# A chunked state recurrence by transition matrices: one solve for all chunks with two right sides

### What does this kernel compute?

```python
h = relu(conv(x) + b_k)                        # 8 taps, 128 -> 64
x1 = layernorm(h); delta = shift(x1) - x1      # six mixes r, w, k, v, a, g
kk = normalised(k * k_k); decay = exp(w)       # per token and channel
def step(S, ...):                              # S is 64 x 64, 248 steps
    sa = S @ -kk_t
    S = S * dec_t + outer(sa, kk_t * a_t) + outer(v_t, k_t)
    o_t = S @ r_t
h = h + (groupnorm(o) + bonus * v) * g @ W_o
xn = layernorm(h); w = top-2 softmax of 8 router logits
h = h + sum_e w_e * (gelu(xn @ W1[e] + b1[e]) @ W2[e] + b2[e])
```

### Which lines change?

The right sides of all chunks are built without the state (`rows_in`), and the inverse is applied to two right sides at once, these rows and the decayed removal keys (`solve_rows`, 128 columns). From the second come, for each chunk, a matrix that carries the state to the next chunk and a matrix that reads it (`transitions`); a chunk's state is then one product with the state before (`chunk_state`), and all chunks are read at the end. The removal keys are turned as a third "hat". The last level of the inverse is laid out by odd and even chunks. Norms and router use 128x64 blocks in place of pairs of 64x64. The Gelu table is seated between two levels of quad 0's inverse, the wait of the second `up` on the router is dropped, and the orders of all engines are rearranged (not shown: the third hat comes after `level_t(0, 2)`; `rows_in(0)` before `level_y(0, 4)`; `solve_rows`, `written_values`, `transitions`, `written_rows` and the two `chunk_state` of quad 0 between levels 1 and 2 of quad 1; `read_values`, `read_rows` and `read_states` after them). The removed functions of the recurrence are those printed above, and their lines are left out here.

```diff
+            t.rows_in = late.rearrange("p k n -> p (k n)").rearrange("p (a c k t) -> p a c k t", a=2, c=NCH, k=4)
+            t.RR, t.hats = t.rows_in[:, :, :, 0::2, :], t.rows_in[:, :, :, 1::2, :]
+            t.x_sum, t.h_pre = late[:, 2, :].rearrange("p (s n) -> p s n", s=QUAD), late[:, 3, 0:2 * T].rearrange("p (r n) -> p r n", r=2)
+            t.r_in = early[:, 0:2, :].rearrange("p b (m k t) -> p (b m) k t", m=4, k=2)
+            t.uw = early[:, 2:4, :]
+            t.reads = early[:, 4, 0:2 * 3 * D].rearrange("p (b c t) -> p b c t", b=2, c=3)
+            t.GT = early[:, 5, 0:4 * D].rearrange("p (b c d) -> p b c d", b=2, c=2)
...
-                    for a, b in CROSS:
-                        last = mm(bank(q, a)[dup[b], c:c + 1], Q[q].kk2[dup[a], chunk_b(c, b)], half_ones[dup[a], a:a + 1], start=True, stop=True)
+                    for b in range(2):
+                        last = mm(bank(q, 0)[dup[b], 2 * c:2 * c + 2], Q[q].kk2[:, chunk_b(c, b)], half_ones, start=True, stop=True)
...
-                turn(q, 3, (Q[q].bt, Q[q].kt)[k], "hats_turned")
+                if k < 2:
+                    turn(q, 3, (Q[q].bt, Q[q].kt)[k], "hats_turned")
+                else:
+                    turn(q, 3, Q[q].ar[:, 0, :], "hats_turned")
...
+                    for j in range(2):
                         for b in range(2):
-                            for a in range(2):
-                                last = mm(bank(q, 2)[dup[a], chunk_b(c, b)], t.Y[dup[a], c, b, :], t.XT[dup[a], c, b, :],
+                            for k, odd in CROSS:
+                                c, m = 2 * j + odd, 2 * j + b
+                                last = mm(bank(q, 2 + k)[dup[odd], m * HALF:(m + 1) * HALF], t.Y[dup[k], c, b, :], t.XT[dup[k], c, b, :],
...
+            def rows_in(q):
+                pe.wait_ge(S[q]["v_act"], nth(q, "v_act"))
+                pe.wait_ge(S[q]["y_ready"], nth(q, "y_ready", LEVELS - 1))
+                for j in range(2):
+                    for a in range(2):
+                        for odd, b in CROSS:
+                            c, at = 2 * j + odd, NCH * HALF + (2 * j + a) * D
+                            last = mm(bank(q, b)[dup[odd], at:at + D], Q[q].NA[dup[b], a, c, 1, :], value(q, c, a, b), start=True, stop=True)
+                last.then_inc(S[q]["r_done"], 1)
+            def solve_rows(q):
+                t = Q[q]
+                pe.wait_ge(S[q]["r_ready"], nth(q, "r_ready"))
+                pe.wait_ge(S[q]["hats_ready"], nth(q, "hats_ready"))
+                pe.wait_ge(S[q]["z_ready"], nth(q, "z_ready"))
+                for j in range(2):
+                    for a in range(2):
+                        for odd, b in CROSS:
+                            k, m = a ^ b, 2 * j + b
+                            last = mm(bank(q, 2 + odd)[dup[b], (2 * j + a) * P:(2 * j + a + 1) * P],
+                                      t.aT[dup[odd], (4 * k + m) * HALF:(4 * k + m + 1) * HALF],
+                                      t.r_in[dup[odd], 4 * b + 2 * j + a, :, :].rearrange("p k t -> p (k t)"), start=True, stop=True)
+                last.then_inc(S[q]["uw_done"], 1)
+            def solved(q, a, b, c, k):
+                at = (2 * (c // 2) + a) * P + k * D
+                return Q[q].uw[dup[b], c % 2, at:at + D]
+            def written_values(q):
+                pe.wait_ge(S[q]["r_ready"], nth(q, "r_ready"))
+                pe.wait_ge(S[q]["hats_ready"], nth(q, "hats_ready"))
+                for c in range(NCH - 1):
+                    for a, b in CROSS:
+                        mm(bank(q, b)[dup[a], c * D:(c + 1) * D], Q[q].hats[dup[b], a, c, 1, :], value(q, c, a, b), start=c == 0,
+                           stop=False, skip_group_check=True)
+            def transitions(q):
+                t = Q[q]
+                pe.wait_ge(S[q]["uw_even"], nth(q, "uw_even"))
+                pe.wait_ge(S[q]["uw_odd"], nth(q, "uw_odd"))
+                for c in range(1, NCH):
+                    n = 2 if c < NCH - 1 else 1
+                    for a, b in CROSS:
+                        last = mm(bank(q, 2 + b)[dup[a], (c - 1) * P:(c - 1) * P + n * D], solved(q, a, b, c, 1),
+                                  t.rows_in[dup[b], a, c, 0:n, :].rearrange("p k t -> p (k t)"), start=True, stop=True)
+                last.then_inc(S[q]["qg_done"], 1)
+            def written_rows(q):
+                pe.wait_ge(S[q]["uw_even"], nth(q, "uw_even"))
+                pe.wait_ge(S[q]["uw_odd"], nth(q, "uw_odd"))
+                for c in range(NCH - 1):
+                    for a, b in CROSS:
+                        last = mm(bank(q, b)[dup[a], c * D:(c + 1) * D], Q[q].hats[dup[b], a, c, 0, :], solved(q, a, b, c, 0), start=False,
+                                  stop=c == 0, skip_group_check=True)
+                last.then_inc(S[q]["st_done"], 1)
+            def chunk_state(q, c):
+                t = Q[q]
+                pe.wait_ge(S[q]["gt_ready"], nth(q, "gt_ready"))
                 pe.wait_ge(S[q]["st_ready"], nth(q, "st_ready", 2 * c - 1))
                 for b in range(2):
                     for a in range(2):
+                        last = mm(bank(q, b)[dup[a], c * D:(c + 1) * D], t.GT[dup[a], b, c - 1, :], t.states[dup[a], c - 1, b, :], start=False,
+                                  stop=True, skip_group_check=True)
+                last.then_inc(S[q]["st_done"], 1)
+            def read_values(q):
+                t = Q[q]
+                pe.wait_ge(S[q]["read_ready"], nth(q, "read_ready"))
+                for c in range(NCH):
+                    for a in range(2):
+                        for b in range(2):
+                            mm(bank(q, 2 + a)[dup[b], c * D:(c + 1) * D], t.RR[dup[b], a, c, 1, :], value(q, c, a, b), start=c == 0,
+                               stop=False, skip_group_check=True)
+            def read_rows(q):
+                t = Q[q]
+                pe.wait_ge(S[q]["read_ready"], nth(q, "read_ready"))
+                for c in range(NCH):
+                    for a in range(2):
+                        for b in range(2):
+                            last = mm(bank(q, 2 + a)[dup[b], c * D:(c + 1) * D], t.RR[dup[b], a, c, 0, :], solved(q, a, b, c, 0), start=False,
+                                      stop=c == 0, skip_group_check=True)
+                last.then_inc(S[q]["o_part"], 1)
+            def read_states(q):
+                t = Q[q]
+                pe.wait_ge(S[q]["o_part"], nth(q, "o_part"))
+                pe.wait_ge(S[q]["read_ready"], nth(q, "read_ready"))
+                pe.wait_ge(S[q]["st_ready"], nth(q, "st_ready"))
+                for c in range(1, NCH):
                     for a, b in CROSS:
+                        last = mm(bank(q, 2 + a)[dup[b], c * D:(c + 1) * D], t.reads[dup[a], b, c - 1, :], t.states[dup[a], c - 1, b, :],
                                   start=False, stop=True, skip_group_check=True)
                 last.then_inc(S[q]["o_done"], 1)
...
-                    for a, b in CROSS:
-                        last = mm(bank(q, 2 + a)[dup[b], c * EXPERTS:(c + 1) * EXPERTS], Q[q].xnT[dup[a], chunk_b(c, b)],
-                                  w_router[dup[a], EXPERTS * a:EXPERTS * (a + 1)], start=True, stop=True)
+                    for b in range(2):
+                        last = mm(bank(q, 2)[dup[b], 2 * c * EXPERTS:2 * (c + 1) * EXPERTS], Q[q].xnT[:, chunk_b(c, b)], w_router, start=True, stop=True)
...
-                    if e == 1:
-                        pe.wait_ge(S[q]["top"], 1)
...
-                copy((Q[q].bh_tm, Q[q].kh_tm)[k], bank(q, 3)).then_inc(S[q]["hats_ready"], 1)
+                to, at = ((Q[q].hats[:, :, :, k, :], rows(bank(q, 3))) if k < 2 else
+                          (Q[q].r_in[:, :, 1, :], bank(q, 3).rearrange("p (m t) -> p m t", t=D)))
+                copy(to, at).then_inc(S[q]["hats_ready"], 1)
...
-            def move_r(q, c):
-                act.wait_ge(S[q]["r_done"], nth(q, "r_done", c + 1))
-                copy(Q[q].r_sb[:], pair(q, 0, 0, D)).then_inc(S[q]["r_ready"], 1)
+            def move_r(q):
+                act.wait_ge(S[q]["r_done"], nth(q, "r_done"))
+                act.wait_ge(S[q]["y_ready"], nth(q, "y_ready"))
+                copy(Q[q].r_in[:, :, 0, :].rearrange("p (b m) t -> p b m t", b=2),
+                     pair(q, 0, NCH * HALF, NCH * D).rearrange("p b (m t) -> p b m t", t=D)).then_inc(S[q]["r_ready"], 1)
+
+            def move_even(q):
+                act.wait_ge(S[q]["uw_done"], nth(q, "uw_done"))
+                copy(Q[q].uw[:, 0, :], bank(q, 2)).then_inc(S[q]["uw_even"], 1)
+
+            def move_transitions(q):
+                act.wait_ge(S[q]["qg_done"], nth(q, "qg_done"))
+                copy(Q[q].GT, pair(q, 2, 0, 2 * P).rearrange("p b (c k d) -> p b c k d", c=2, k=2)[:, :, :, 1, :]).then_inc(S[q]["gt_ready"], 1)
...
+            move_hat(0, 2)
+            seat_gelu(0)
             move_z(0, 3)
             move_t(0, 3)
...
```

(204 more changed lines are left out.)

135 lines of the change are left out of this document (53 added, 82 removed).

### What does the profiler show before the change?

The page is one execution under the profiler, slowest core; times in us unless marked ns, Lnnn a source line. Parts: engine busy times, 40 slices in busy tenths (PEclk is TensorE's granted clock), DMA queues, the critical chain, the costliest instruction groups (busy, mean ns, idle before and its releaser), DMA issues.

```text
span 135.9 us, 6089 instructions; the slowest of 8 cores (133.3 to 135.9 us)
## 1 busy us (share of the span) xinstructions
PE 117.7 (87%) x2774; PEld 80.5 (59%) x2774; DVE 73.6 (54%) x155; ACT 67.1 (49%) x128; POOL 39.1 (29%) x68
## 2 busy tenths in 40 slices
PE   0299998999999999798898788968899999999980
PEld 0167764352476659687786766843656357795660
DVE  0341245979988897742443556574954853461450
ACT  4101445898935774334434350369257766435600
POOL 8103040653290600000000404004087000798330
PEclk9999999999999999999999999999999999999999
DMA  4970001300040000000000000000000000000004
GB/s 113 206 241 3 5 0 43 128 5 0 5 154 7 10 0 5 5 5 0 5 5 5 5 5 0 5 5 0 5 0 5 0 0 7 5 5 0 5 5 154
DMA packets 2090, 3.94 MB, mean 29 GB/s; under 512 B 144, under 2 KB 1168, under 8 KB 2064
## 3 DMA queue, kind: packets, MB, share of 16 engines
q1 hardware_dynamic: 2064, 3.55, 8.6%
HBM read 3.02 MB, written 0.52 MB: 26 GB/s over the span
## 4 chain that ended last, share of the span: by engine, by line
PE 74%; DVE 9%; ACT 7%; DMA 3%; issue 3%; POOL 1%; SPq 0%; DVEq 0%; ACTq 0%
PE psum L748 11%; PE psum L735 10%; PE psum L430 10%; PE psum L387 8%; PE psum L595 5%; DMA late<-in_x 3%; PE psum L611 3%; PE psum L462 3%; PE psum L558 2%; PE psum L439 2%; PE psum L776 2%; PE psum L762 2%; PE psum L671 1%; PE psum L472 1%; PE psum L658 1%
## 5 line engine op out<-in xcount | busy, mean ns | idle before, releaser
L332 POOL TENSOR_TENSOR st<-st,minus_half 128x8 f32<-128x8 f32 x6 | 10.3, 1712 | 53.8 <-DVE st L1245 53.8
L349 POOL TENSOR_TENSOR kT<-kT,early 128x512 f32<-128x512 f32 x12 | 15.1, 1277 | 18.2 <-DVE early L1425 17.9
L1101 ACT ACTIVATE early<-psum,rest 128x512 f32<-128x512 f32 x24 | 15.3, 690 | 3.8 <-PE psum L735 3.7
L735 PE MATMUL psum<-staged_hats,w_up 64*64 64x512 f32 x128 | 16.8, 606 | 0.1
L1425 DVE TENSOR_TENSOR early<-psum,conv_sum_gate 128x512 f32<-128x512 f32 x14 | 9.7, 690 | 10.9 <-PE psum L748 9.6
L748 PEld LDWEIGHTS psum<-rest,early 128*64 128x64 f32 x384 | 12.1, 138 | 5.7 <-issue 4.0
L748 PE MATMUL psum<-rest,early 128*64 128x64 f32 x384 | 13.3, 224 | 0.2 <-DVE kT L1425 0.2
L430 PE MATMUL psum<-late,w_step 128*64 128x248 f32 x32 | 5.6, 497 | 5.9 <-DMA late<-in_x 5.9
L1339 DVE TENSOR_TENSOR gate_rows<-psum,rest 128x512 f32<-128x512 f32 x10 | 6.9, 690 | 4.1 <-PE psum L595 4.1
L1076 ACT COPY aT_XT<-psum 128x512 f32<-128x512 f32 x8 | 4.7, 587 | 6.8 <-PE psum L387 6.8
L430 PEld LDWEIGHTS psum<-late,w_step 128*64 128x64 f32 x32 | 3.1, 178 | 7.2 <-issue 5.9
(11 more groups left out here) (210 smaller groups left out, 274.0 us busy)
## 6 DMA issues: line engine op xcount, KB each, us to landing
front<-in_front SPq DMA_DIRECT2D x1, 577.5 KB, 7.9
rest<-in_rest SPq DMA_DIRECT2D x1, 568.0 KB, 3.6
late<-in_x SPq DMA_DIRECT2D x2, 256.0 KB, 5.2
late<-in_x SPq DMA_DIRECT2D x1, 512.0 KB, 7.1
w_up<-in_up SPq DMA_DIRECT2D x1, 512.0 KB, 3.5
out<-sq_y SPq DMA_DIRECT2D x2, 256.0 KB, 2.8
first<-in_first SPq DMA_DIRECT2D x1, 268.0 KB, 3.5
```

Source lines behind the costliest of these rows:

```text
L332: nc.gpsimd.tensor_tensor(Q[q].st[:, 1, :], Q[q].st[:, 0, :], minus_half[:], ALU.pow).then_inc(S[q]["norm_rstd"], 1)
L349: nc.gpsimd.tensor_tensor(t.acc[:], t.acc[:], t.product[:, e % 2, :], ALU.add).then_inc(S[q]["added"], 1)
L735: last = mm(bank(q, k)[dup[b], :], w_up[dup[a], e, b * HALF:(b + 1) * HALF], Q[q].xnT[dup[a], :], start=True, stop=True)
L1101: activation(Q[q].hid[e % HID_SLOTS][a], bank(q, UP_BANKS[n % len(UP_BANKS)]), ACT.Gelu, bias=b_up[:, e:e + 1]).then_inc(S[q]["act_done"], 1)
```

### How fast was the old version?

| | |
|---|---|
| profiled execution | 137.72 us, span of its slowest core 135.9 us |
| TensorE busy | 117.7 us (87%) |
| VectorE busy | 73.6 us (54%) |
| ScalarE busy | 67.1 us (49%) |
| GpSimd busy | 39.1 us (29%) |
| TensorE share of the chain that ended last | 74% |
| granted TensorE clock of the slowest core | 1.0 throughout |

### What happened to the run time?

The kernel now needs 3.2% more time.

The kernel after takes 142.77 us (median of 11 runs, 141.71 to 144.01) against 138.13 us for the kernel before in the same rounds: ratio 1.0318, 95% interval 1.0277 to 1.0358. It is 3.2% slower; the forecast was 134.4 us.

A forecast was written before the change was run, and what follows sets the result against it. The prediction took TensorE to bound the kernel; its terms, -1.9 (slow groups), -3.4 (idle time), -0.8 (norms, router), -0.5 (last inverse level) and +3.1 (added products), summed to -3.5 us, so 134.4 us, range 132.2 to 137.0 us.

The forecast's parts named there:

- TensorE bounds the kernel, so idle time and work come straight off the end: Whole kernel: TensorE never idle from 100 to 130 us; work or 60-100 us idle time removed shortens the end.
- TensorE's idle time from 60 to 100 us falls from 5.9 to 2.5 us: Chunk recurrence, norms and router, 60 to 100 us: fewer handovers cut idle time by 3.4 us, Gelu load included.
- Eight slow groups of the recurrence a quad vanish, 1.9 us; the added products and transposes cost 3.1 us: Recurrence, both quads: fewer solves save 1.9 us; a third transpose group and more 64-column products add 3.1 us.
- Norms and router as half as many, wider products save 0.8 us: Norms and router, both quads: sixteen small norm products took 0.64 us; halving them and the router's gives 0.8 us.
- The Gelu load leaves the chain, 1 us: Gelu table load, 1.28 us at 89.45 us, moves to about 56 us under inverse products; counted within the 3.4 us.
- The last level of the inverse, laid out crosswise, saves 0.5 us: Last level of the inverse: ordering it crosswise gives 0.5 us.
- The way to the other side: Inverse levels: ScalarE's wider copies, third hat and table load delay TensorE, giving 139.5 us; slower by over 2%: chance 0.07.

### Why was the prediction wrong?

**The main cause.** The kernel is 3.2% slower because TensorE runs out of instructions in it. Its stream comes in blocks through a DMA queue of its own, and in the kernel after TensorE stands still in the middle of groups of 64x64 products for 2.4 to 3.3 us a core (0 to 0.8 us before), each time until 2.2 us or more after the last fetch began. These pauses (a mean of 2.65 us against 0.3 us) are about half of the 4.4 to 4.6 us lost. Behind the first of them the granted clock fell to 0.50 for 3.4 us in the profiled execution, on five of eight cores, where eight transposes took 1.68 us instead of 1.02 us and the solve 1.91 us instead of 1.03 us: 1.5 us on the slowest core. Over twelve executions of the kernel after, cores with a mean clock under 0.99 took 140.1 us in the mean and the others 138.9 us, where the profiled cores before took 135.3 us. So some 1.2 us go with the clock, and cores without the fall lose most of the time too. About 1 us of the slowest core's loss is put down to neither, and its cause stays open.

Shown of the pauses: with 128 more instructions ahead, the pause at 62 us left its products on every core and came up elsewhere, though the kernel took 145.2 us; with 1.06 us of filler in its place the kernel took 142.2 us, no more than without (142.8 us), and the clock stayed up in the profiled execution. The Trainium skill (Runtime: NRT & Kernel Launch, Instruction fetch mechanics) states blocks of 16 KiB, 256 instructions, and that the fetch is hidden by the engine's issue rate. The first agrees: 22 fetches, 0.36 MB, for 5500 recorded TensorE instructions. The second does not hold here, where groups of 64 instructions run in 0.47 us; the measurement decides.

**Why it needs both parts.** The recurrence alone, in the old orders, took 138.0 us (ratio 0.9975, 0.9947 to 1.0003), norms and router alone 139.6 us (1.0077, 1.0047 to 1.0106), both in the old orders 143.7 us (1.0406, 1.0343 to 1.0469). (The last also drops one wait behind the router, which is worth 0.6 us at most.) The recurrence puts long runs of small products side by side (around 60 us `level_y(1, 0)`, `rows_in(0)` and `level_y(0, 4)`, 192 instructions in 1.6 us) where short groups had stood between waits. The wide norms take 64 instructions out ahead of them, so the blocks begin elsewhere: with the recurrence alone a fetch began at 61.6 us, behind `level_y(0, 4)`; with both, at 62.6 us, just ahead of it (it ran at 63.4 us), and it paused for 1.16 us. The pauses of a core add up to 0 to 0.7 us with the recurrence alone and to 2.8 to 4.6 us with both. Norms end at 38 us and the router begins behind 87 us, and their groups take as long as before, so their own cost can't be the 3.4 us that is lost between. That the 64 instructions alone do it, and not something else of the wide norms, is argued from that; the two-part kernel with 64 instructions given back was not tried.

**Point by point.**

- *TensorE bounds the kernel, so idle time and work come straight off the end.* Right in the main, and it is how the loss arose: the first router products began 4.7 us later in the mean of the cores, and nothing behind them made up for it. It doesn't hold for every piece of the chain: the Gelu load, put among the levels of the inverse in the kernel before, was made up for by later waits.
- *TensorE's idle time from 60 to 100 us falls from 5.9 to 2.5 us.* The step that failed, and 3.4 us of the forecast gain hung on it. It rose to 7.7 us. I looked only at waits that were there and not at what feeds the engine when they are gone. And the waits themselves did not shrink: with the recurrence alone, which has few pauses, TensorE was idle for 5.9 us from 60 to 100 us as before (2.38 us against 2.41 us of it up to 80 us), since the new recurrence waits for ScalarE and VectorE in turn (1.0 us for the copied transition matrices, 0.9 us for the last level's copy, 0.7 us for the solved rows).
- *Eight slow groups of the recurrence a quad vanish, 1.9 us; the added products and transposes cost 3.1 us.* With the recurrence alone TensorE was busy for 118.5 us against 117.7 us, and the time did not change. The two terms and the waits together came to nothing, not to the forecast 2.2 us less.
- *Norms and router as half as many, wider products save 0.8 us.* Failed. In the kernel before with that change alone, the norms of a quad took 0.63 us instead of 0.64 us and the router 0.65 us both times: one product took about as long (0.2 us), but fewer ran at the same time. The kernel became 0.8% slower, with a mean of 0.9 us a core marked issue against 0.3 us before.
- *The Gelu load leaves the chain, 1 us.* Failed in size. It sat on the chain at 58.05 us instead, with 0.20 us more for the instruction that calls for it. Moved in the kernel before alone, it left the time at 138.0 us (ratio 1.0007), and put back in the kernel after it gave 141.7 us against 142.8 us, with overlapping intervals.
- *The last level of the inverse, laid out crosswise, saves 0.5 us.* Right where the chain shows it: 0.69 us instead of 0.95 us for quad 0.
- *The way to the other side.* It named ScalarE's wider copies, third hat and table load in the exchange of levels, with 139.5 us. The load did stand on the chain, but without it there the kernel still took 141.7 us. The main cause is not in that rival, which had the side right and the time too low.

### What carries over to other kernels?

Where an engine runs hundreds of short instructions without a wait, its instruction supply is a resource: look for "issue" pauses in the middle of a group, and see whether each ends at about the same distance from a fetch of the instruction queue (2.2 to 3.4 us here). A change that removes waits or shortens the stream can then cost more than it saves, and two parts that alone changed the time by -0.3% and +0.8% can cost 4% together, so time them apart and together. Wide products that halve the count but lose the sharing of the array by quarters were not cheaper here (0.64 and 0.63 us): compare the group's whole time from its first to its last product, not the number of products and not its piece of the chain, which an overlap with its neighbour cuts short (0.48 us for the router group of the kernel before that took 0.65 us).

### What did the runs show of the hardware that was not expected?

- After a fetch for TensorE began, a starved TensorE went on 2.2 to 3.4 us later, though the packet itself took 0.9 to 1.5 us in the kernel after. 1.06 us of filler, eight instructions, was enough to take the pause at 62 us away on four cores and to leave 0.3 to 0.5 us of it on the others.
- The clock fell behind a pause on some cores and not on others: to 1.2 GHz for 3.4 us behind pauses of 1.16 to 1.71 us on five cores, and not there on three with a pause of 1.16 us each. On the slowest core TensorE was 0.21, 0.36 and 0.58 us busy in the three microseconds before.
- Thirty-two products of a single column took 6.88 us, 0.215 us each, all in the same half of the array, where eight 128x64 products of two columns took 0.63 us, 0.08 us each. The first stood ahead of the trace's first record of the clock, so part of the difference can be the clock. A shift of the stream by idle products isn't free.
